# A decoder of two layers on one core: x loaded alone, rows spread from SBUF to SBUF, and three smaller moves

**Trace summary.** One profiled execution on the slowest core, in us unless ns is written; L12 is line 12 of the kernel. 1 busy time (PEld: TensorE's weight loads), 2 busy tenths in 40 slices (PEclk: granted clock), 3 DMA queues, 4 the chain that ended last, 5 costly groups with the idle time before them and its releaser, 6 DMA issues.

```text
span 615.5 us, 12946 instructions
## 1 busy us (share of the span) xinstructions
PE 560.1 (91%) x4865; PEld 343.2 (56%) x4865; DVE 362.2 (59%) x793; ACT 258.3 (42%) x528; POOL 306.4 (50%) x384
## 2 busy tenths in 40 slices
PE   4988998999798999999988599989999997999898
PEld 3445665444545666665664256655555554465477
DVE  3435675799845556552575377657676754872241
ACT  0223453200385566563455055635566564204340
POOL 1608672889764445330036188949799862300000
PEclk9798999999888999999999779989999998999999
DMA  7199507200006333231205993011220021025511
GB/s 262 58 178 174 209 2 312 124 1 0 1 2 189 117 102 100 100 102 64 87 14 111 170 185 163 2 45 45 70 87 2 2 88 69 0 77 187 200 44 61
DMA packets 31549, 58.54 MB, mean 95 GB/s; under 512 B 3915, under 2 KB 22877, under 8 KB 29441
## 3 DMA queue, kind: packets, MB, share of 16 engines
q1 hardware_dynamic: 30629, 55.47, 32.2%
q10 hardware_dynamic: 860, 2.26, 1.0%
HBM read 49.77 MB, written 6.63 MB: 92 GB/s over the span
## 4 chain that ended last, share of the span: by engine, by line
PE 64%; DVE 12%; DMA 5%; ACT 4%; issue 3%; POOL 2%; SPq 1%; DVEq 0%; ACTq 0%; POOLq 0%
PE PS L1309 59%; PE PS L1313 4%; DVE R L1117 3%; DVE R L1114 3%; DMA R<-qk_scr 2%; DMA R<-in_experts_dram 2%; SPq L417 1%; DVE mx L1088 1%; PE PS L1332 1%; DVE X L956 1%; DVE stats L951 1%; DMA qk_scr<-R 1%; DVE xn L966 1%; ACT R L868 1%; ACT xnT L704 1%
## 5 line engine op out<-in xcount | busy, mean ns | idle before, releaser
L1309 PE MATMUL PS<-R 128*128 128x256 f16 (+5 forms) x1880 | 205.7, 279 | 6.5 <-POOL R L652 2.7
L1309 PEld LDWEIGHTS PS<-R 128*128 128x128 f16 (+4 forms) x1880 | 128.7, 104 | 85.5 <-issue 46.8
L1088 DVE TENSOR_REDUCE mx<-PS 128x4 bf16<-128x512 f32 x128 | 82.2, 684 | 43.2 <-PE PS L1309 35.7
L793 ACT ACTIVATE R<-PS 128x512 f32<-128x512 f32 x128 | 69.4, 594 | 79.7 <-PE PS L1309 79.6
L585 POOL TENSOR_TENSOR R<-mx,causal 128x512 bf16<-128x512 bf16 x64 | 66.8, 1064 | 48.8 <-DVE mx L1088 35.2
L1309 PE MATMUL PS<-xnT,R 128*128 128x512 f16 (+1 forms) x348 | 85.5, 387 | 2.1 <-ACT xnT L704 2.1
L585 POOL TENSOR_TENSOR R<-mx,R 128x512 bf16<-128x512 bf16 x64 | 65.5, 1044 | 13.3 <-PE PS L1309 6.9
L1164 DVE TENSOR_TENSOR R<-R,wr 128x512 f32<-128x512 f32 (+1 forms) x46 | 33.2, 723 | 59.6 <-ACT R L868 59.4
L868 ACT ACTIVATE R<-PS,small 128x512 f32<-128x512 f32 (+1 forms) x50 | 34.3, 685 | 51.7 <-PE PS L1309 51.7
L1309 PEld LDWEIGHTS PS<-xnT,R 128*128 128x128 f16 (+1 forms) x348 | 34.4, 100 | 35.9 <-issue 3.6
L533 POOL TENSOR_SCALAR veps<-mv 128x1 f32<-128x1 f32 (+1 forms) x30 | 7.1, 237 | 73.9 <-DVE mv L952 73.8
(11 more groups left out here) (196 smaller groups left out, 802.9 us busy)
## 6 DMA issues: line engine op xcount, KB each, us to landing
R<-in_experts_dram SPq DMA_DIRECT2D x6, 1536.0 KB, 9.3
R<-qk_scr SPq DMA_DIRECT2D x48, 128.0 KB, 6.4
qk_scr<-R SPq DMA_DIRECT2D x16, 256.0 KB, 4.5
wr<-g_scr SPq DMA_DIRECT2D x16, 256.0 KB, 3.0
R<-in_w_dram SPq DMA_DIRECT2D x1, 3200.0 KB, 18.7
R<-in_w_dram SPq DMA_DIRECT2D x1, 3168.0 KB, 11.4
R<-in_toe_dram SPq DMA_DIRECT2D x1, 2048.0 KB, 14.7
wr<-g_scr SPq DMA_DIRECT2D x10, 192.0 KB, 2.8
```

The costliest lines, as they stand in the source:

```text
L793: s.activation(PTm[:, n % 4, 4 * k:4 * k + 4, :], bank(2 + (2 * n + k) % 3).rearrange("p (h q) -> p h q", h=4), ACT.Exp, scale=c["sc"]).th ...
L1088: v.tensor_reduce(mx[:, n % 4, 4 * k:4 * k + 4], bank(k).rearrange("p (h k) -> p h k", h=4), AX.X, ALU.max).then_inc(S("att_mx"), 1)
L1309: return nc.tensor.matmul(o_, l, r, start=start, stop=stop)
```

**Timings so far.**

| | us |
|---|---|
| median of 3 runs (616.02 to 618.9) | 617.46 |
| the profiled execution's own time | 617.25 |
| its span | 615.5 |
| PE busy | 560.1 (91%) |
| VectorE busy | 362.2 (59%) |
| GpSimd busy | 306.4 (50%) |
| ScalarE busy | 258.3 (42%) |
| the chain that ended last: PE, VectorE, DMA | 64%, 12%, 5% |

**Computes.**

```python
x = x + attention(layernorm(x))             # 16 heads of 16, causal softmax
x = x + long_convolution(layernorm(x), ctx) # kv = v*k outer, causal convolution, contracted with ctx
x = x + experts(layernorm(x))               # 2 shared + 16 routed of 176, top 4
x = x + attention(layernorm(x))             # as the first, with biases
x = x + cross_attention(layernorm(x), ctx)  # 32 query heads, 8 key heads of 8, two masks
x = x + experts(layernorm(x))               # 32 of 128, 3 of 8 groups, top 4, capacity 20 slots per expert
```

**Patch.** The kernel issues x first and alone: the first attention's weights go to the same queue behind x, ctxT waits until they have landed, and the small constants and bias rows wait for x. An activation whose result is not used runs on ScalarE while x is on its way. The features of the query and key weights are reordered on the host, so that a head's rows stand where one transfer from `pair` to QS or KS can take them; the scratch in DRAM is gone, and each 128-row part is spread as soon as its high and low parts are there. The pairs lie in two separate halves. The copies of the gates stand at unit 3 of the first experts instead of unit 4. The first cross queries are projected at steps 14 and 15 instead of 15 and 16. The second layer's sixth group of experts has a place of its own (in xn and ctxT), so the ring is six groups long.

```diff
-        pair1 = four_parts(R2[:, 0:4096])
+        pair0 = [pair0[:, :, :, half * HF:(half + 1) * HF] for half in range(NH)]
+        pair1 = [t.bitcast(F16).rearrange("p (s c t) -> p s c t", s=4, c=DC) for t in (R2[:, 0:2048], R1[:, 9216:11264])]
...
+        E2 = [xn[:, 0:6, :].rearrange("p (e w) d -> p e (w d)", e=2), ctxT[:, :, 0:3 * D]]
...
-        qk_scr = [nc.dram_tensor(f"qk_scr{i}", (4, D, T), F16, kind="Internal").ap() for i in range(3)]
...
-        QUERIES = {15: [(0, 0)], 16: [(0, 1)], 19: [(1, 0)], 21: [(1, 1)], 23: [(2, 0)], 25: [(2, 1)], 27: [(3, 0)], 29: [(3, 1)]}
+        QUERIES = {14: [(0, 0)], 15: [(0, 1)], 19: [(1, 0)], 21: [(1, 1)], 23: [(2, 0)], 25: [(2, 1)], 27: [(3, 0)], 29: [(3, 1)]}
...
             for b in range(B):
                 load(X[:, b, :], A["x"][:, b, :], f"x_loaded{b}")
+            load(WTs[0][:, :, :, :], A["wt_a0"], "w_a0")
+            sp.wait_ge(S("w_a0"), 16)
             load(ctxT[:, :, :], A["ctxT"], "ctxT_loaded")
...
+            def spread(to, row, src, dv, sem):
+                sp.dma_start(to[row:row + dv], src).then_inc(S(sem), 16)
+
             def stack(c):
...
                     for n, w in enumerate(first_products(c, half)):
-                        sp.wait_ge(S("att_qk_hi"), past(c, "qk_hi") + 4 * half + 2 * (n + 1))
-                        sp.wait_ge(S("att_qk"), past(c, "qk") + 4 * half + 2 * (n + 1))
-                        for part in (2 * w, 2 * w + 1):
-                            sp.dma_start(scr[part, :, ts].rearrange("(c p) t -> p c t", p=P),
-                                         c["pair"][:, part, :, ts]).then_inc(S(f"att_parked{half}{w}"), 16)
-                    for w in first_products(c, half):
-                        sp.wait_ge(S(f"att_parked{half}{w}"), past(c, "parked") + 32)
-                        stack_rows(scr, (QS, c["KS"])[w], ((0, 0, 1), (2, 3, 2))[w], c, ts, f"att_stacked{half}")
+                        to = (QS, c["KS"])[w]
+                        for cc in range(DC):
+                            sp.wait_ge(S("att_qk_hi"), past(c, "qk_hi") + 4 * half + 2 * n + cc + 1)
+                            sp.wait_ge(S("att_qk"), past(c, "qk") + 4 * half + 2 * n + cc + 1)
+                            for term, part in enumerate(((0, 0, 1), (2, 3, 2))[w]):
+                                spread(to[:, :, ts], 64 * cc + dv * term, c["pair"][half][:, part, cc, :], dv,
+                                       f"att_stacked{half}")
...
+            def stack_cross(to, src, parts, rows, sem):
+                for tile in range(4):
+                    for term, part in enumerate(parts):
+                        spread(to, 32 * tile + 8 * term, src(tile, rows)[:, part, :], 8, sem)
...
             experts(16, 20)
+            sp.wait_ge(S("xh_lo"), split_before(5) + B)
+            experts(20, 22)
+            sp.wait_ge(S("hs"), NH * DC)
+            experts(22, 24)
             for gr in range(NGR):
-                if gr + 5 < NGR:
+                if gr + 6 < NGR:
                     sp.wait_ge(S("y_ps"), gr + 1)
-                    experts(GE * (gr + 5), GE * (gr + 6))
+                    experts(GE * (gr + 6), GE * (gr + 7))
...
-                for half in range(NH):
-                    for w in range(2):
-                        act.wait_ge(S(f"att_parked{half}{w}"), past(SELF1, "parked") + 32)
...
-            act.dma_start(WTs[0][:, :, :, :], A["wt_a0"]).then_inc(S("w_a0"), 16)
+            act.wait_ge(S("const"), 1)
+            s.activation(nT[:, 0, 0:1], ident[:, 0:1], ACT.Copy)
+            act.wait_ge(S("x_loaded7"), 16)
             act.dma_start(small[:, :], A["small"]).then_inc(S("small"), 16)
             act.dma_start(bbc[:, :, :], A["rows"]).then_inc(S("rows"), 16)
...
-                if i == 4:
+                if i == 3:
                     gates()
...
+        order = np.arange(w.shape[0]).reshape(shape).transpose((1, 2, 0) if split else (0, 2, 1)).ravel()
+        return w[order]
```

More of the change, by code:

```diff
@@ L257, in past @@
                 units = a["upb"] * B
-                total += {"qk_ps": 2 * 4, "qk_hi": 2 * 4, "qk": 2 * 4, "stacked": 16 * 12, "parked": 16 * 2,
+                total += {"qk_ps": 2 * 4, "qk_hi": 2 * 4, "qk": 2 * 4, "stacked": 16 * 12,
                           "s": units, "st": units, "pv": units, "nT": units, "t1": units, "att": units,
@@ L287, in batch_at, with turned_at @@
             return None, None
+        def turned_at(run, t):
+            c, b = batch_at(run, t, 10)
+            if run is FIRST or (c is SELF1 and b < 2):
+                return c, b
+            c, b = batch_at(run, t, 11)
+            return (None, None) if c is SELF1 and b < 2 else (c, b)
         def number(c, u):
@@ L293, in decoder_kernel @@
         STAGE = {"a0": 0, "a1": 3, "ax": 4}
-        QUERIES = {15: [(0, 0)], 16: [(0, 1)], 19: [(1, 0)], 21: [(1, 1)], 23: [(2, 0)], 25: [(2, 1)], 27: [(3, 0)], 29: [(3, 1)]}
+        QUERIES = {14: [(0, 0)], 15: [(0, 1)], 19: [(1, 0)], 21: [(1, 1)], 23: [(2, 0)], 25: [(2, 1)], 27: [(3, 0)], 29: [(3, 1)]}
         def query_place(q, cc):
-            return bank(1, 256) if (q, cc) == (0, 1) else PS[:, 5, 256:512]
+            return PS[:, 5, 256:512]
         def unit_heads(c, u):
@@ L353, in weights_of @@
                 return EV[:, e0 - WRING:e1 - WRING, :]
-            return EW[:, e0 - WRING - GE:e1 - WRING - GE, :]
+            if e0 < WRING + 2 * GE:
+                at, e = divmod(e0 - WRING - GE, 2)
+                return E2[at][:, e:e + e1 - e0, :]
+            return EW[:, e0 - WRING - 2 * GE:e1 - WRING - 2 * GE, :]
         def pieces(gr):
@@ L400, in _, with stack @@
                 load(X[:, b, :], A["x"][:, b, :], f"x_loaded{b}")
+            load(WTs[0][:, :, :, :], A["wt_a0"], "w_a0")
+            sp.wait_ge(S("w_a0"), 16)
             load(ctxT[:, :, :], A["ctxT"], "ctxT_loaded")
-            def stack_rows(scr, to, parts, c, ts, sem):
+            def spread(to, row, src, dv, sem):
+                sp.dma_start(to[row:row + dv], src).then_inc(S(sem), 16)
+            def stack(c):
                 dv = c["dv"]
[L406 to L421, removed]
                 for half in range(NH):
@@ L462, in _ @@
                 gates(n)
-            sp.wait_ge(S("kx_lo"), NH)
-            for part in range(2):
-                sp.dma_start(qk_scr[2][2 + part, 0:64, :], kx[:, part, :]).then_inc(S("kx_parked"), 16)
             sp.wait_ge(S("att_proj"), B)
@@ L474, in _ @@
             sp.wait_ge(S("w16_lo"), 2 * NB0)
-            sp.wait_ge(S("kx_parked"), 32)
-            stack_rows(qk_scr[2], KSx, (2, 3, 2), CROSS, slice(0, T), "kx_stacked")
+            sp.wait_ge(S("kx_lo"), NH)
+            stack_cross(KSx, lambda tile, rows: kx[rows * tile:rows * tile + rows], (0, 1, 0), 16, "kx_stacked")
             def experts(e0, e1):
@@ L488, in _ @@
                 sp.wait_ge(S("qx_lo"), 2 * (q + 1))
[L489 to L492, removed]
                 sp.wait_ge(S("att_st"), past(SELF1, "st") + 2 * SELF1["upb"] * (q + 1))
-                stack_rows(qk_scr[2], QS, (0, 0, 1), CROSS, ts, f"qx_stacked{q}")
+                stack_cross(QS[:, :, ts], lambda tile, rows: qx[rows * (tile % 2):rows * (tile % 2) + rows, :, tile // 2, ts],
+                            (0, 0, 1), 64, f"qx_stacked{q}")
             sp.wait_ge(S("att_proj"), 2 * B)
@@ L721, in prepare @@
             def prepare(c, stage):
-                act.wait_ge(S("small"), 16)
                 i = 0
@@ L727, in prepare @@
                         xnt(stage, b)
+                    act.wait_ge(S("small"), 16)
                     for w in first_products(c, half):
@@ L731, in prepare @@
                             act.wait_ge(S("att_qk_ps"), past(c, "qk_ps") + i)
-                            s.activation(c["pair"][:, 2 * w, cc, half * HF:(half + 1) * HF], bank(2 * w + cc), ACT.Identity,
+                            s.activation(c["pair"][half][:, 2 * w, cc, :], bank(2 * w + cc), ACT.Identity,
                                          bias=bcol[:, c["qb"], 2 * w + cc:2 * w + cc + 1]).then_inc(S("att_qk_hi"), 1)
@@ L745, in cross_queries @@
                 act.wait_ge(S("qx_ps"), DC * q + cc + 1)
+                act.wait_ge(S("kx_stacked"), 16 * 12)
                 s.activation(qx[:, 0, cc, q * 256:(q + 1) * 256], query_place(q, cc), ACT.Identity,
@@ L749, in attention @@
             def attention(run):
-                if run is SECOND:
-                    for half in range(NH):
-                        for w in range(2):
-                            act.wait_ge(S(f"att_parked{half}{w}"), past(SELF1, "parked") + 32)
                 for t in steps(run, 13):
@@ L782, in attention @@
                                      ACT.Copy).then_inc(S("att_attT"), 1)
-                    c, b = batch_at(run, t, 11 if run is FIRST else 12)
+                    c, b = turned_at(run, t - 1)
                     if c:
@@ L987, in prepare @@
                 for half in range(NH):
```

(33 more changed lines are left out.)

**After the run.** Run time went down by 2.9%.

The change makes the kernel faster: 597.81 us (597.35 to 604.27, 4 runs) against 618.02 us before (616.02 to 618.9, 4 runs), a ratio of 0.9709 with a 95% interval of 0.9661 to 0.9757. Measured a second time, beside the experiments, the changed kernel took 600.37 us (598.74 to 601.16) against 617.8, a ratio of 0.9717 (0.9686 to 0.9749). So it gained 17 to 20 us.

A forecast was written before the change was run, and what follows sets the result against it. The prediction took TensorE to bound the kernel nearly everywhere and counted only gaps closed ahead of it: 6 + 1.5 + 5 + 2.5 + 2 + 1 + 1.8 = 19.8 us, so 617.5 becomes 598 us, between 589 and 606.

The forecast's parts named there:

- Start: First projections: x loaded alone and ScalarE's table fetched early, beginning near 11 us, 6 us; shorter idle before them, 1.5.
- Second attention's gap: Ahead of the second attention: without the DRAM write, spreads land near 341 us, just before the projections end; 5 us.
- Clock behind that gap: Stretch behind the second attention's wait, granted a clock of 0.69: less idle should return another 2.5 us.
- Cross queries: Ahead of the cross attention: queries come a step sooner and skip the write, saving 2 of the 2.28 us.
- Gates: First experts: gate copies held TensorE for 2.95 us; moved one unit ahead they give back 1 us.
- Sixth place: Second layer's experts: last group asked for one group sooner, idle of 1.67 us goes, 1.8 with its forerunner's.
- The other side: Both later attentions: SBUF-to-SBUF transfers into 16 partitions take three times as long, some 20 us more, 621 us; slower 0.03.

The follow-up runs named there:

- second trace: The changed kernel again, no edit, beside the experiments: a traced execution of 600.02 us; that run took 600.37 us, ratio 0.9717.
- first trace: The changed kernel as first measured against the kernel before: its slowest execution, 604.27 us, where the median was 597.81 us.

**Why the prediction was nearly right in its sum, and which step failed.**

The forecast was 598 us out of seven terms, and the time was 597.81, and 600.37 when measured again. The main cause is the one it named: TensorE, busy 560.1 us before and 560.4 and 558.3 in the two traces after, waits less, 42.1 and 40.0 us instead of 55.4. Putting parts back one at a time cost 3.4 us (x loaded beside the others: 603.76 us), 4 to 7 us (rows through DRAM in their old order: 604.25 us) and 8.1 us (the three smaller moves undone together, that is the gate copies a unit earlier, the cross queries a step earlier and the place for a sixth group of experts: 608.47 us). That makes 15.5 to 18.5 of the 17 to 20.

The granted clock moved as well, over the whole kernel. Eight executions of the changed kernel were granted 0.966 to 0.977 on the mean, thirteen of the kernel before 0.956 to 0.964, and within one kernel the faster executions had, on the whole, the higher clock (604.27 us at 0.966, 598.26 at 0.974, 597.35 at 0.977). At about the same clock, 615.0 to 617.4 us at 0.964 before and 604.27 at 0.966 after, the two kernels lie 11 to 13 us apart. So an estimated 4 to 9 of the 17 to 20 us go with the clock; which part of the change raised it isn't shown. The terms, one by one:

- **Start, 6 us, and 1.5 of clock.** The first projections were to begin near 11 us instead of 17.57. They began at 13.22 in one execution and at 11.40 in another, which also ran them in 7.13 us instead of 9.63. Of the six executions traced with x loaded alone, the three that began them by 11.55 us ran them at full clock, in 7.1 us, and the three that began them at 12.02 or later took 8.8 to 9.9. In the end the part is worth less than 7.5: 3.4 us for the loads by putting them back, and about 1.5 for the table fetched early, as projections began at 16.07 us with that alone. The mechanism was right, the size too large, and the clock's share depends on the execution.
- **Second attention's gap, 5 us.** The rows were to go straight from SBUF to SBUF instead of through DRAM and land just before the last projection ends. It was 4.2: idle of 5.65 us became 1.49 and 1.37, as the rows landed 1.4 us behind the last projection. The price of a transfer was right: the spreads moved 124 GB/s between 320 and 336 us of the second trace, in packets of 0.9 KB on the mean, and the reads from DRAM in the kernel before moved 126 between 342 and 347 us, the figure that the estimate used. The Trainium skill, DMA: Bandwidth & Descriptors, section on why small descriptors are slow, says that transfers from SBUF to SBUF do not suffer the penalty of small pieces. At this size the traces show no such advantage: beside the spreads' 124 GB/s stand the 126 of the kernel before, and 150 between 323 and 327 us with the reads from DRAM put back in their old order.
- **Clock behind that gap, 2.5 us: the step that failed.** The prediction held that less idle ahead of the second attention gives clock back to its first 20 us, which had been granted 0.69 of full clock. With the gap cut to 1.49 us they were granted 0.74, and the way took as long, 25.16 us from the first scores to the first output projection before and after (24.82 in the second trace): 0 to 0.3 us instead of 2.5. With less idle the fall came later. In the first 15 us from the first scores on, in steps of 5, the kernel before and the changed one in its first trace:

```profile
348.07:353.07 5.00, 3.31 (x21) 1.02 (x21) 2.05 (x4) 0.00 (x0) 2.04 (x2) 0.50 1.03 212
353.07:358.07 5.00, 4.96 (x37) 2.25 (x38) 3.44 (x4) 1.57 (x2) 3.64 (x4) 0.50 1.16 125
358.07:363.07 5.00, 5.00 (x70) 2.74 (x68) 3.41 (x6) 3.08 (x7) 3.81 (x5) 0.75 1.19 147
...
339.30:344.30 5.00, 3.09 (x22) 0.95 (x22) 2.73 (x5) 0.00 (x0) 2.99 (x3) 0.88 1.17 119
344.30:349.30 5.00, 4.95 (x47) 2.92 (x48) 3.70 (x5) 1.09 (x2) 3.19 (x5) 0.50 1.12 118
349.30:354.30 5.00, 5.00 (x60) 2.72 (x57) 2.48 (x5) 2.45 (x5) 4.18 (x4) 0.60 0.98 162
```

  The clock (third number from the right) is better in the first 5 us, where TensorE is busy 3 of them and waits for VectorE, and worse in the third, where it is busy throughout. All eight traces are alike in this: with 4.16 to 5.65 us of idle ahead (three kernels that send the rows through DRAM) the first scores ran at half speed from the first product on; with 1.49 or less (the other five) they began at full clock and fell to 1.2 GHz 2 to 4 us later. The gap filled with unused products did not prevent that fall, and the kernel took 600.07 us. So the idle ahead was not all that cost the clock. The Trainium skill, TensorE: Matmul & The Clock Gate, section on how the gate's oscillation bites, puts such falls down to gaps in TensorE's work. The three kernels with a gap of 4.16 us or more agree with it; the later fall came behind first units that wait 0.85 us each, and another one, in the first experts, with TensorE busy all the time, so no gap of the kind that the change closed explains those. Their cause stays open.
- **Cross queries, 2 us.** They were to come a step sooner and skip the write to DRAM. The gap of 2.28 us became 0.59, so the size was near, but one half of the reason was wrong: skipping the write brings hardly anything. Twelve reads were issued in 0.31 us each before, twelve spreads cost 0.61, which takes back what the write had cost; with the rows through DRAM in their old order the wait was 0.74 us, hardly longer. The step earlier carries it: with the three moves undone TensorE waited 3.99 us here.

The chain of waits shows it, in the changed kernel's first trace and in the kernel before (start, us, what; SPq is the issuing queue):

```profile
396.64 0.61 SPq L422
...
397.29 2.36 DMA R<-CT
399.65 0.05 issue
399.69 0.93 PE PS L1314 x10
```

```profile
407.95 0.31 SPq L417
...
408.30 2.00 DMA R<-qk_scr
410.30 0.05 issue
410.34 0.93 PE PS L1309 x10
```

From the first issue to landing the changed kernel needs 9.6 us (390.06 to 399.65), the one before 8.2 (402.12 to 410.30), write and all.

- **Gates, 1 us.** TensorE's idle ahead of the first product down went from 2.67 us, in the row below of the kernel before, to 0.72 and 1.28: 1.4 to 2.0 us. With the three moves undone it was 1.78, so 0.5 to 1.1 us of it is what that move brought, near the forecast. The prediction put the whole wait down to them; in the kernel before, the low part of a block of weights on GpSimd (L652) was ready within 0.1 us of them.

```profile
187.15 2.74 PE L1309 MATMUL PS<-R 128*128 128x256 f16 x12 [2.67 <-POOL R L652]
```

- **Sixth place, 1.8 us.** No wait for experts is left; with the three moves undone there are 1.73 and 0.59 us of it: 2.3.
- **The other side, 621 us**, asked for spreads from SBUF to SBUF three times as slow as reads from DRAM. They ran at 124 GB/s, the reads at 126 to 150.

So the sum held in part by luck. The start brought about 4.9 us instead of 7.5 and the clock behind the second attention's gap 0 to 0.3 instead of 2.5; the three moves made up for it with 8.1, where the terms that they carry (queries, gates, sixth place) had 4.8. Each of these differences is smaller than the 7 us by which executions of the changed kernel differ (597.35 to 604.27).

**What to carry to other kernels.**

A transfer's price has two parts, and they move apart: its bytes cost no less from SBUF than from DRAM here, while another order of rows doubled what the queue took to issue it (306 ns to 609 and 646). Where many small transfers are issued one behind the other ahead of a wait, count the issues first; ahead of the cross attention, moving the work that feeds them a step earlier was worth 3.4 us, the shorter way 0.2. And do not count on a clock that returns when a gap closes: fill the gap with unused products first, which costs a line, and look.

**What the runs showed of the hardware that was not expected.**

- Issuing a transfer of the same bytes (32 KB) took 306 ns with the old order of rows and 646 (from DRAM) or 609 (from SBUF) with the new one, in the cross attention; 430 and about 600 in the self attention (128 KB). Each wrote into as many partitions in both orders. Why the order matters was not tried.
- TensorE's granted clock fell to 0.50 while it was busy in the whole of three stretches of 5 us (265 to 280 us of the second trace, 0.69, 0.50 and 0.50). Among the same products the first trace had a shorter fall (0.69 between 272.9 and 277.9 us, 0.97 in the next 5), and the kernel before had none there. It cost that execution 4.7 us against the first trace; what sets it off stays open.
- Executions of one kernel on one core differ by several us with the mean clock that they are granted: 604.27 us at 0.966 and 597.35 at 0.977.
